# Adjacency build in a graph network: edge ranges on a grain of 32, fetched by SyncE from DRAM, and column sums on four column tiles

**Profile.** One profiled execution on the slowest core, in us unless ns is written; L12 is line 12 of the kernel. 1 busy time (PEld: TensorE's weight loads), 2 busy tenths in 40 slices (PEclk: granted clock), 3 DMA queues, 4 the chain that ended last, 5 costly groups with the idle time before them and its releaser, 6 DMA issues.

```text
span 1793.1 us, 29893 instructions
## 1 busy us (share of the span) xinstructions
PE 1459.6 (81%) x8781; PEld 921.9 (51%) x8781; DVE 1135.8 (63%) x3402; ACT 409.3 (23%) x748; POOL 990.5 (55%) x1273
## 2 busy tenths in 40 slices
PE   5999999886998789779698799659777777877775
PEld 3555555464553455367476677525444444444443
DVE  5999999835354355632412643469777777787777
ACT  1444444412111111100101461012222221222220
POOL 0322222577777777777740000277777777777770
PEclk9999999988999899958687889879999999999997
DMA  4122112111111321120000000183333233333330
GB/s 106 60 61 61 56 56 62 52 7 25 30 54 37 101 71 39 27 50 2 4 2 0 1 22 1 33 104 88 79 80 80 79 77 75 82 80 79 82 98 15
DMA packets 127184, 95.12 MB, mean 53 GB/s; under 512 B 54454, under 2 KB 112851, under 8 KB 126995
## 3 DMA queue, kind: packets, MB, share of 16 engines
q1 hardware_dynamic: 97858, 69.58, 14.2%
q0 software_dynamic: 27648, 24.55, 6.9%
q10 hardware_dynamic: 1608, 0.06, 0.1%
HBM read 72.98 MB, written 21.13 MB: 52 GB/s over the span
## 4 chain that ended last, share of the span: by engine, by line
PE 44%; POOL 25%; DVE 12%; issue 10%; DMA 4%; ACT 3%; POOLq 2%; ACTq 0%; SPq 0%; DVEq 0%
POOL adj L578 24%; PE ps L1483 18%; PE ps L1535 6%; DVE H L677 5%; PE ps L1378 3%; PE ps L1384 2%; PE ps L1661 2%; PE ps L1577 2%; PE ps L1509 2%; PE ps L1407 2%; PE ps L1591 2%; ACT adj L1313 1%; DVE H L678 1%; DMA S<-relu 1%; POOLq L522 1%
## 5 line engine op out<-in xcount | busy, mean ns | idle before, releaser
L1680 PE MATMUL ps<-adj 128*128 128x392 f16 x2496 | 451.6, 340 | 120.6 <-DVE adj L1101 120.5
L578 POOL DMA_INDIRECT adj<-hv_nodes,H x416 | 459.4, 1104 | 132.0 <-issue 126.2
L555 POOL DMA_INDIRECT zst<-in_node_type,zix x416 | 416.1, 1000 | 157.7 <-issue 131.3
L1680 PEld LDWEIGHTS ps<-adj 128*128 128x128 f16 x2496 | 242.6, 100 | 301.2 <-DVE adj L1101 120.7
L1483 PE MATMUL ps<-adj,H 128*96 128x384 f16 (+3 forms) x1800 | 321.9, 342 | 48.9 <-ACT H L1250 48.9
L1483 PEld LDWEIGHTS ps<-adj,H 128*96 128x96 f16 (+1 forms) x1800 | 207.0, 116 | 158.2 <-issue 59.7
L677 DVE TENSOR_SCALAR H<-dinv_q,big 128x400 f16<-128x400 f16 x784 | 200.2, 317 | 26.9 <-PE ps L1378 26.5
L1378 PE MATMUL ps<-H 128*128 128x400 f16 x784 | 162.9, 340 | 21.7 <-DVE H L678 20.4
L1095 DVE TENSOR_SCALAR adj<-adj,H 128x784 f16<-128x784 f16 x416 | 177.3, 428 | 0.0
L524 POOL COPY big<-big 128x12 f32 x196 | 31.2, 197 | 223.2 <-DVE H L678 178.3
L1378 PEld LDWEIGHTS ps<-H 128*128 128x128 f16 x784 | 81.1, 116 | 106.3 <-issue 60.2
(11 more groups left out here) (303 smaller groups left out, 1719.9 us busy)
## 6 DMA issues: line engine op xcount, KB each, us to landing
adj<-type_src_rows SPq DMA_DIRECT2D x104, 119.0 KB
adj<-gate_edges SPq DMA_DIRECT2D x104, 96.0 KB
S<-in_edge_attr SPq DMA_DIRECT2D x104, 80.0 KB
zst<-in_node_type,zix POOLq DMA_INDIRECT x416
adj<-hv_nodes,H POOLq DMA_INDIRECT x416, 2.7
S<-relu SPq DMA_DIRECT2D x24, 216.0 KB
gate_edges<-big SPq DMA_DIRECT2D x26, 192.0 KB, 2.2
gate_edges<-S SPq DMA_DIRECT2D x26, 192.0 KB, 2.0
```

The source lines that it names most:

```text
L555: g.indirect_dma_start(out=zst[:, j % 2, k:k + 1], out_offset=None, in_=d["node_type"][:, None], in_offset=bass.IndirectOffsetOnAxis(ap=zi ...
L578: g.indirect_dma_start(out=lh[:, b % LB, k, :], out_offset=None, in_=HV_d, in_offset=bass.IndirectOffsetOnAxis(ap=ldst[:, c:c + 1], axis=0 ...
L1680: ins = mm(ps[:, 2 * g_ + c, 0:SH], mst[:, par, k, 2 * FW * g_:2 * FW * (g_ + 1), :].rearrange("p m a -> p (m a)"), ohn[:, par, k, c * SH: ...
```

**Starting point.**

| what | value |
|---|---|
| time, median of 3 runs (lowest to highest) | 1792.76 us (1790.55 to 1794.41) |
| the profiled execution: its own time, its span | 1794.86 us, 1793.1 us |
| mean granted TensorE clock | 0.913 |
| busy in 100 to 200 us: PE, DVE, ACT, POOL | 93.26, 91.35, 44.79, 27.66 us |
| last strip's 25 column-sum matmuls (L1407), from 344.10 us | 4.83 us |

**Task.**

```python
deg = segment_sum(ones, dst, num_segments=n)
norm = dinv[src] * dinv[dst]
out = segment_sum(h[src] * norm[:, None], dst, num_segments=n)
```

**Patch.** A window's edge range may now begin at any multiple of 32 edges, and three chunks of 128 edges are taken in place of four. The edge codes are written once to DRAM (`E_d`), in edge order, and SyncE loads each window's 384 codes from there: four value loads and four transfers per group, two groups ahead. GpSimd no longer loads registers or copies codes. The starts come from 13 compares in place of 4. The column sums are spread over four 32-column tiles of the array, and the sums of the four tiles are joined when the row is turned into a column.

```diff
+WSL = 3
+GRAIN = 32
+NGR = NCHUNK // GRAIN
 # SyncE
-            sp.dma_start(dst_i, d["dst"]).then_inc(s["in_edges"], 16)
+            sp.dma_start(dst_i, d["dst_rows"]).then_inc(s["in_edges"], 16)
...
+            sp.wait_ge(s["keys_prep"], 1)
+            sp.dma_start(E_d.rearrange("(p c) t -> p (c t)", p=P), edges.rearrange("p c t -> p (c t)")).then_inc(s["const_kept"], 16)
+            def load_group(n, slot):
+                e0 = [sp.value_load(e0i[0:1, bass.ds(n * 4 + j, 1)], min_val=0, max_val=EP - WSL * P) for j in range(4)]
+                for j in range(4):
+                    sp.dma_start(raw[:, slot, j, :, :].rearrange("p k t -> p (k t)"),
+                                 E_d[bass.ds(e0[j], WSL * P), :].rearrange("(p k) t -> p (k t)", k=WSL)).then_inc(s[f"raw_in{slot}"], 16)
+            sp.wait_ge(s["const_kept"], 32)
+            sp.wait_ge(s["e0_ready"], 1)
+            load_group(0, 0)
+            load_group(1, 1)
...
-            with sp.Fori(0, NPAIR // 2 - 1) as i:
+            def two_groups(i, last=False):
                 load_attr(i * 2 + 2, 0)
+                sp.wait_ge(s["key_ready"], i * 2 + 1)
+                load_group(i * 2 + 2, 0)
                 load_attr(i * 2 + 3, 1)
                 store_gate(i * 2, 0)
+                if not last:
+                    sp.wait_ge(s["key_ready"], i * 2 + 2)
+                    load_group(i * 2 + 3, 1)
                 store_gate(i * 2 + 1, 1)
+            with sp.Fori(0, NWIN // 8 - 1) as i:
+                two_groups(i)
 # GpSimd, group_keys
-                c0 = [pool.value_load(c0i[0:1, bass.ds(n * 4 + j, 1)], min_val=0, max_val=NCHUNK - WCH) for j in range(4)]
-                for j in range(4):
-                    ins = g.tensor_copy(raw[:, slot, j, :, :], edges[:, bass.ds(c0[j], WCH), :])
+                pool.wait_ge(s[f"raw_in{slot}"], (n - slot) * 32 + 64)
 # VectorE, window_onehots (L676), and TensorE, window (L1377)
-                for k in range(WCH):
+                for k in range(WSL):
 # TensorE, sum_degrees; ScalarE now copies all 128 rows of the sums
-                    ins = mm(ps[0:1, 6, 0:SCW], ones16[:, 0:1], adj[:, k, bass.ds(c * SCW, SCW)], start=(k == 0), stop=(k == NT - 1))
+                    j = 32 * (k % 4)
+                    ins = mm(ps[j:j + 32, 6, 0:SCW], one_first, adj[:, k, c * SCW:(c + 1) * SCW], start=(k < 4), stop=(k >= NT - 4))
...
-            with pe.Fori(0, SC // 2) as cc:
+            for cc in range(SC // 2):
```

More of the change, by code:

```diff
@@ L125, in build @@
         HQ_d = nc.dram_tensor("h_nodes", [NP, C], F32, kind="Internal").ap()
+        E_d = nc.dram_tensor("edge_codes", [EP, 3], F32, kind="Internal").ap()
         CM_d = nc.dram_tensor("merge16", [P, 80], F32, kind="Internal").ap()
@@ L164, in build @@
         src_i = big[:, NCHUNK:2 * NCHUNK].bitcast(I32)
-        c0i = big[0:1, 2 * NCHUNK:2 * NCHUNK + NWIN].bitcast(I32)
+        e0i = big[0:1, 2 * NCHUNK:2 * NCHUNK + NWIN].bitcast(I32)
         edges = big[:, 1200:1200 + 3 * NCHUNK].rearrange("p (c t) -> p c t", t=3)
@@ L170, in build @@
         wtab = big[:, 2864:2864 + NWIN]
[L172 to L175, removed]
+        raw = big[:, 1032:1032 + 72].rearrange("p (b w k t) -> p b w k t", b=2, w=4, t=3)
+        key = big[:, 3060:3060 + 24].rearrange("p (b w k) -> p b w k", b=2, w=4)
+        last_f = big[:, 3092:3092 + NGR]
         ones1 = big[:, 3116:3117]
@@ L185, in build @@
         iota_w = dinv_q[:, 0:200].bitcast(F16)
-        c0f = Hf[0:1, 3200:3200 + NWIN]
-        degrow = H[0:1, 4224:4224 + 6 * SCW]
-        degrow_end = dinv_q[0:1, 400:400 + SCW // 2].bitcast(F16)
+        e0f = Hf[0:1, 2112:2112 + NWIN]
+        degrow = H[:, 4224:4224 + 6 * SCW]
+        one_first = dinv_q[:, 208:224].bitcast(F16)
+        degrow_end = dinv_q[:, 400:400 + SCW // 2].bitcast(F16)
         all_keys = Hf[:, 2400:2400 + NCHUNK]
-        cmp_w = Hf[0:104, 2320:2320 + NWIN * 4].rearrange("p (g w) -> p g w", g=4)
+        cmp_w = Hf[:, 2320:2320 + NWIN * NGR // 2].bitcast(F16).rearrange("p (g w) -> p g w", g=NGR)
         attr = Sflat[0:2 * RBF, 0:1024].rearrange("p (b e) -> p b e", b=2)
@@ L265, in build @@
         names = """merge_ready third_done third_evac gate_zero in_gate in_small in_edges in_types in_x in_cw tables_tt tables_T t_onehot t_mm t_evac tn_stored
-            consts ones_row c0_cmp c0_sum c0_ready keys_prep dve_step pool_step
+            consts raw_in0 raw_in1 e0_cmp e0_sum e0_ready keys_prep dve_step pool_step
             t_emb t_mm1 t_rel t_mm2 bias_ready t_r
@@ L269, in build @@
             attr_in0 attr_in1 z_done silu_done gate_done g_evac gstored0 gstored1 cw_ready
-            pool_passed ones_ready deg_mm deg_row deg_tr rows_summed total_mm total_ready all_keys_ready all_onehots0 all_onehots1 all_used0 all_used1 all_step all_step_passed
+            pool_passed ones_ready deg_mm deg_row deg_tr rows_summed total_mm total_ready all_keys_ready all_onehots0 all_onehots1 all_used0 all_used1 all_step
             all_evac all_deg deg_col dinv_stored dinv_in
@@ L346, in _ @@
         def _(sp):
-            sp.dma_start(dst_i, d["dst"]).then_inc(s["in_edges"], 16)
-            sp.dma_start(src_i, d["src"]).then_inc(s["in_edges"], 16)
-            sp.dma_start(last_i, d["dst"][P - 1:P, :].rearrange("o (p g) -> (o p) g", g=4)).then_inc(s["in_edges"], 16)
+            sp.dma_start(dst_i, d["dst_rows"]).then_inc(s["in_edges"], 16)
+            sp.dma_start(src_i, d["src_rows"]).then_inc(s["in_edges"], 16)
             sp.dma_start(cw, d["edge_weight"]).then_inc(s["in_cw"], 16)
@@ L377, in _ @@
                 sp.dma_start(o, i).then_inc(s["w0_in"], 16)
-            with sp.Fori(0, NPAIR // 2 - 1) as i:
+            def two_groups(i, last=False):
                 load_attr(i * 2 + 2, 0)
+                sp.wait_ge(s["key_ready"], i * 2 + 1)
+                load_group(i * 2 + 2, 0)
                 load_attr(i * 2 + 3, 1)
                 store_gate(i * 2, 0)
+                if not last:
+                    sp.wait_ge(s["key_ready"], i * 2 + 2)
+                    load_group(i * 2 + 3, 1)
                 store_gate(i * 2 + 1, 1)
+            with sp.Fori(0, NWIN // 8 - 1) as i:
+                two_groups(i)
+            two_groups(NWIN // 8 - 1, last=True)
+            for g in range(NWIN // 4 - 1, NPAIR - 2, 2):
+                load_attr(g + 2, 0)
+                load_attr(g + 3, 1)
+                store_gate(g, 0)
+                store_gate(g + 1, 1)
             store_gate(NPAIR - 2, 0)
@@ L413, in _ @@
             sp.wait_ge(s["bn_aff"], 1)
-            sp.wait_ge(s["const_kept"], 32)
+            sp.wait_ge(s["const_kept"], 48)
             w3g = w.rearrange("p (g f) -> p g f", g=3)
@@ L435, in _ @@
             quarter_used(sp, 2, 3)
-            sp.wait_ge(s["const_kept"], 16)
             sp.dma_start(ident16, ID_d).then_inc(s["ident_in"], 16)
@@ L513, in _ @@
             g.memset(ones16, 1.0).then_inc(s["ones_ready"], 1)
+            g.memset(lok, 0.0)
             g.iota(wtab, [[WIN, NWIN]], base=0, channel_multiplier=0, allow_small_or_imprecise_dtypes=True).then_inc(s["consts"], 1)
             pool.wait_ge(s["consts"], 4)
-            pool.wait_ge(s["keys_prep"], 1)
-            pool.wait_ge(s["c0_ready"], 1)
             def group_keys(n, slot):
                 pool.wait_ge(s["onehots_built"], n * 4 + 1)
-                c0 = [pool.value_load(c0i[0:1, bass.ds(n * 4 + j, 1)], min_val=0, max_val=NCHUNK - WCH) for j in range(4)]
-                for j in range(4):
-                    ins = g.tensor_copy(raw[:, slot, j, :, :], edges[:, bass.ds(c0[j], WCH), :])
-                ins.then_inc(s["pool_step"], 1)
-                pool.wait_ge(s["pool_step"], n * 3 + 1)
+                pool.wait_ge(s[f"raw_in{slot}"], (n - slot) * 32 + 64)
                 pool.sem_inc(s["pool_passed"], 1)
-                g.tensor_tensor(key[:, slot, :, :], raw[:, slot, :, :, 0], bc(wtab[:, bass.ds(n * 4, 4)].unsqueeze(2), [P, 4, WCH]), ALU.subtract).then_inc(s["pool_step"], 1)
-                g.tensor_copy(lok[:, slot, :, :], raw[:, slot, :, :, 2])
-                pool.wait_ge(s["pool_step"], n * 3 + 2)
+                g.tensor_tensor(key[:, slot, :, :], raw[:, slot, :, :, 0], bc(wtab[:, bass.ds(n * 4, 4)].unsqueeze(2), [P, 4, WSL]), ALU.subtract).then_inc(s["pool_step"], 1)
+                g.tensor_copy(lok[:, slot, :, 0:WSL], raw[:, slot, :, :, 2])
+                pool.wait_ge(s["pool_step"], n * 2 + 1)
                 pool.sem_inc(s["pool_passed"], 1)
                 g.tensor_scalar(key[:, slot, :, :], key[:, slot, :, :], float(WIN), -1.0, ALU.min, ALU.max).then_inc(s["pool_step"], 1)
-                pool.wait_ge(s["pool_step"], n * 3 + 3)
+                pool.wait_ge(s["pool_step"], n * 2 + 2)
                 g.tensor_tensor(key[:, slot, :, :], key[:, slot, :, :], raw[:, slot, :, :, 1], ALU.add).then_inc(s["key_ready"], 1)
@@ L600, in _ @@
```

(46 more changed lines are left out.)

**After the run.** The edit cost 2.0% of the run time.

| | before | with the change |
|---|---|---|
| time, median (lowest to highest), 4 runs each | 1791.65 us (1789.59 to 1794.41) | 1827.66 us (1819.44 to 1838.39) |
| profiled execution: its own time, span | 1794.86, 1793.1 us | 1819.73, 1817.8 us |
| last window's product ends | 340.29 us | 376.32 us |
| first addition of the identity to `adj` (build stage over) | 356.29 us | 389.40 us |
| gather stage, first to last L1680 / L1707 matmul | 1182.5 to 1763.9 us | 1217.5 to 1788.7 us |

The change is slower by about 2%: ratio 1.0203, 95% interval 1.0133 to 1.0274. The build stage ends 33.1 us later. From there to the gather stage the two traces differ by 2 us; in this one profile the gather stage is 10.2 us shorter, so the profiled execution shows 24.9 us more and the median 36 us.

What follows compares the result with a forecast made beforehand. It took SyncE's loop of loads, transfers and waits to bound the build stage, 12.1 us for two groups against 12.3. About 7 us over 24 pairs and 3.5 us at the end gave likeliest 1781 us, range 1733 to 1808.

Steps and rivals of the forecast that it cites:

- about 4.8 us a group: Build stage: VectorE and the TensorE loop by themselves need about 4.8 us per four windows, from 6.1, saving 60 us.
- the faster engines would wait for SyncE: Build stage: VectorE and TensorE, made faster, wait for SyncE's loads and transfers, so most of the gain is lost.
- the limit that it gave to SyncE: Build stage, two groups: eight loads 5.2 us and 14 issues 5.6 us, 10.8 us; with waits 12.1 us, against 12.3 before.
- a loop of waits: SyncE waits for the second group's gate before fetching the next; stores, loads, landing, keys, windows and hand-overs total 12.1 us.
- about 7 us over 24 pairs: Build stage: the gain left over 24 pairs of groups once the faster engines wait for SyncE.
- The price of one value load: SyncE's range-start loads: priced from GpSimd's 2.62 us for four, so eight loads cost 5.2 us per two groups.
- The case that the prediction named for the slower side: SyncE's loads or issues take 1 us more a pair: 13 us a pair, about 1806 us; chance of slower 0.26.
- 3.5 us from the last column sum: End of build stage: the last column sum, 4.83 us before, gets some 3.5 us shorter on four tiles.

**Why the prediction was wrong.**

The main cause of the slowdown, 36.0 us in the median, is SyncE's own instruction time. In the build stage it now needs 13.6 us for two groups of windows and waits for nothing, while the kernel before took 12.3 us for two groups. Over some 24.5 pairs that is 32 us; 3.9 us come at the start and 2.9 us are gained at the end, together the 33 us by which the build stage ends later. With SyncE's value loads alone taken away (each range then starts at a fixed place, and some edges are missed), two groups took 10.1 us on average and the kernel 1744.8 us in place of 1827.7 us.

- The prediction said that VectorE and TensorE by themselves would need about 4.8 us a group after the change. That fits: without the value loads VectorE was busy 92.5 us in 100 while a group took 5.05 us on average, which makes about 4.7 us a group (an estimate from these two numbers). The terms listed for it (12 compares of 0.25 us, 1.7 and 0.5 us) add up to 5.2 us and not to 4.8.
- It said that the faster engines would wait for SyncE. That held too: VectorE's busy time fell from 91 to 68 us in 100, and with the fourth compare and product put back the kernel took 1831.2 us, no measurable difference.
- The step that failed is the limit that it gave to SyncE: "10.8 us" of work for two groups, which a loop of waits stretched to 12.1 us, just under the 12.3 us of before. SyncE's work was the limit itself, 13.6 us, and the loop of waits did not come into play: SyncE waited for nothing. (Only without the value loads did SyncE wait for the gate again, 28.8 us between 60 and 300 us.) Its terms were undersized: eight value loads took 6.0 us with their hand-overs instead of 5.2 us, the 14 issues 6.4 us (four code transfers 1.93 us) instead of 5.6 us, and the gaps between them, with the loop's own and the semaphore instructions, took 1.2 us that the sum did not have. The sign hung on a margin of 0.2 us a pair, and the limit was put 1.5 us too low. The gain of "about 7 us over 24 pairs" does not follow from that margin either, which gives 4.8 us.
- The price of one value load, read from GpSimd as 2.62 us for four, was right: one every 0.63 us on SyncE. The Trainium skill, "DMA: Bandwidth & Descriptors", section "Latency and other measured facts", gives a floor of about 600 ns for such a load. The trace agrees with it only if the register instructions around the load are counted: the load itself takes 0.26 us. What the price left out is the first load of each four, 0.86 us up to the next, and the hand-overs.
- The case that the prediction named for the slower side, SyncE 1 us a pair dearer, was the one that came, and more of it: the 1.5 us above.
- It expected 3.5 us from the last column sum. Its 25 products went from 4.83 to 1.50 us; from the last window to the first addition of the identity the kernel before took 16.0 us and the changed one 13.1 us, 2.9 us less.
- It left out the start. The time-embedding chain begins when the last small parameter lands, 19.6 us after the start and not 15.7 us. The write of the edge codes to DRAM falls into that time; that it is the cause was not tried.
- It gave the column sums little weight of their own. On four tiles and put alone into the kernel before, they made it 29 us faster (1765.3 us against 1794.4 us in the runs of the kernel before timed with it, ratio 0.9839; 24.7 us of it in the build stage), since there the sums lie on the loop of TensorE and VectorE: two groups 11.3 us in place of 12.3 us. In the full change SyncE hides this gain.

The Trainium skill, "DMA: Bandwidth & Descriptors", says in the section "Issuing engines are not separate DMA queues" that the sequencer's time to start a transfer "is usually small relative to the DMA itself". For one transfer the trace bears that out in part: 0.53 us from one issue to the next, against 1.6 us to its landing. But the landings overlap and the issues add up on one engine: four transfers of 4.6 KB each hold SyncE for 1.93 us, with the loads for 4.9 us, about as much as VectorE's whole group.

Whether the gain can be had by sharing the loads and transfers among two engines was not tried.

**What to carry to other kernels.**

Before work goes to an engine because it is idle, add up its instructions for one turn of the loop: every value load, issue and the small gaps between them, and compare that with the turn that the other engines will need afterwards, not with the one of before. Where two limits are close, as here 12.1 and 12.3 us, a sum of readings with gaps left out does not give the sign. A change of several parts is best timed by its parts: one of the three here (the column sums) was worth 29 us by itself, and another (the fetch by SyncE) hid it.

**What the runs showed of the hardware.**

Four column-sum products on four 32-column tiles took 0.37 us together at full granted clock, where a single one on one column took 0.35 us. With a granted clock of 0.50 of full (the lower level, 1.2 GHz) three of them took 0.56 us in the changed kernel. The Trainium skill, "TensorE: Matmul & The Clock Gate", section "Why this matters for your kernels", states that small products in distinct column groups run concurrently; the trace agrees.

The gather stage at the end, which none of the edits touches, lasted 581.4 us in the profile of before, 571.2 us in that of the change, and 581.8, 560.0 and 579.6 us in those of the change without its value loads, the change with the fourth product put back, and the kernel before with the column sums alone on four tiles. That is a spread of 22 us, two thirds of what the build stage lost, so parts of a kernel are best compared by their landmarks in the trace. GpSimd's indirect transfers in it, some 400, vary in much the same way: 1110 ns on average in the profile of before, 1088 in that of the change, and 1108, 1067 and 1088 ns in the other three. Why they vary stays open.
